# Attention: the square in Newton's step moves from VectorE to ScalarE, for rows and heads

## The chip, the cores and the metric

One Trainium2 chip, one core. The metric is the device time of one execution in microseconds (us). Each engine runs its own list of instructions in order: TensorE (PE) multiplies matrices, VectorE (DVE) and ScalarE (ACT) work on elements, GpSimd (POOL) adds and subtracts, SyncE (SP) issues DMA transfers. They wait for one another through semaphores only, and an instruction whose wait isn't met holds up all that stand behind it on its engine.

## The reference

The input x is 32 sequences of 256 tokens with 288 features, with one condition vector for each sequence. A first layer rotates x in a learned subspace by a 64 x 64 rotation. A second layer is a conditioned transformer block; its attention half is what matters here:

```
def rmsnorm(x, g, d):
    n = jnp.linalg.norm(x, axis=-1, keepdims=True)
    return x / jnp.maximum(n, EPS) * d ** 0.5 * g
...
h = modulate(rmsnorm(x, g1, D), scale_msa, shift_msa)
qkv = h @ qkv_w.T + qkv_b
...
q = rmsnorm(q, qg, HEAD_DIM)
k = rmsnorm(k, kg, HEAD_DIM)
q = q * HEAD_DIM ** (-0.5)
attn = jax.nn.softmax(jnp.einsum('bhqd,bhkd->bhqk', q, k), axis=-1)
o = jnp.einsum('bhqk,bhkd->bhqd', attn, v)
o = o @ proj_w.T + proj_b
x = x + gate_msa[:, None, :] * o
```

D is 288, and there are 16 heads of 18 features. Each batch needs one inverse root for each of its 256 tokens (the "rows"), and one for each token and each head of q and k (the "heads").

## The kernel before, in words

There are three stages: prepare (weights, rotations, modulation; until about 155 us), attention (about 155 to 855 us, the stage of the change), and the MLP (to the end).

**Rounds.** Attention is a software pipeline over the 32 batches. In each round every engine works on several batches at once: on the exponentials and the output of one, the heads of the next, the rows of the one after. Each engine's order is written out by hand in its `body`; `batch(d)` names the batch that stands d away from the round's centre. The middle rounds are a loop of two batches an iteration. The engines' centres are counted differently, so the same batch may be `batch(1)` in one body and `batch(2)` in another.

**The inverse root.** For the rows, DVE takes `ms` out of PSUM (`mean_square`, L1135, 128 x 256). ACT computes ln = Ln(ms) (`root_log`, L1005) and ry = Exp(-ln / 2) (`root_exp`, L1011), which is an estimate of 1/sqrt(ms), and DVE sharpens it by Newton's step rs = ry (1.5 - 0.5 ms ry^2) in three instructions: `root_first` ru = -0.5 ms ry (L1142), `root_second` rv = ru ry (L1148), `root_third` rs = (rv + 1.5) ry (L1154). For the heads there is the same step on 128 x 32 elements, once for each half t of the tokens: `head_sums` (L1207), `head_guard` (hm, L1213), `head_log` (L1033), `head_exp` (hy, L1040), `head_first` (L1221), `head_second` (L1228), `head_third` (L1235), then `head_gain` (L1242) and `head_norm` (L1250, which scales q and k, 128 x 576).

**What follows the roots.** `scaled` (DVE L1160, three tiles) makes h = x1 * scale * rs; `high` (ACT L1019, three) writes its half-precision high part hha and `low` (DVE, L1172 twice and L1175 once) the low part; the third low part, `low(.., 2)` at L1175, releases `qkv` on PE (L1424), with which PE's round begins. The heads go on through `high_halves` (ACT L1051 to L1053), whose first call releases `low_first` on GpSimd (L954, L955) and whose second releases `low_second` on DVE (L1257, L1258), to the transposes `turn` on PE (L1437) and `copy_turned` (DVE L1268). `scores` (PE L1453) gives the exponentials (`exponential`, ACT L972, eight a round, 128 x 1024 each), these give `values` (PE L1465), `heads_out` (ACT L981) copies their output, and sums, reciprocals and a DMA detour lead to `normalised` (DVE L1275), `normalised_high` (ACT L1060), `normalised_low` (DVE L1281), `project` (PE L1477) and `x2_tile` (DVE L1291).

**ACT's order around the change:** exponential 3, `head_log(0)`, `heads_out`, `head_exp(0)`, `normalised_high`, exponential 4, `head_squares`, `root_log`, `heads_out`, `root_exp`, exponential 5, `z_out` (L987), `head_log(1)`, exponential 6, `head_exp(1)`, exponential 7, `high(0)`, `heads_out(2)`, `high_halves(0)`, `high(1)`, `heads_out(3)`, `high(2)`, `high_halves(1)`.

Of the kernel before, what the change touches and what calls it, by code (L numbers as in the profile page):

```python
# [25 lines left out]
ALU = mybir.AluOpType  # L26
ACT = mybir.ActivationFunctionType
# [16 lines left out]
RS = 256.0  # L44
# [738 lines left out]
def attention(nc, io, dram, keep, sems):  # L783
    with ExitStack() as ctx:
# [3 lines left out]
        def sem(name):  # L788
            return sems.enter_context(nc.semaphore(name))
# [54 lines left out]
        qkv_sb, hss_sb, hm_sb, hr_sb, qkn_sb, low_sb = [  # L844
            sem(n + "_a") for n in ("qkv_sb", "hss_sb", "hm_sb", "hr_sb", "qkn_sb", "low_sb")]
        hnewton = [sem("hnewton0"), sem("hnewton1")]
        rec_sb, om_sb, ol_sb = sem("rec_sb"), sem("om_sb"), sem("ol_sb")
        added, stk_sb = sem("added"), sem("stk_sb")
        sums_in, rec_out, recs_in = sem("sums_in"), sem("rec_out"), sem("recs_in")
# [116 lines left out]
        def on_scalar(act, basis, head):  # L966
# [34 lines left out]
            def root_log(m):  # L1001
# [2 lines left out]
                act.wait_ge(ms_sb, at(m, 1, 1))  # L1004
                nc.scalar.activation(ln[:], ms[:], ACT.Ln, scale=RS * RS).then_inc(ln_sb, 1)  # L1005

            def root_exp(m):
                if m is None:
                    return
                act.wait_ge(ln_sb, at(m, 1, 1))  # L1010
                nc.scalar.activation(ry[:], ln[:], ACT.Exp, scale=-0.5).then_inc(ry_sb, 1)  # L1011
# [23 lines left out]
            def head_exp(m, t):  # L1035
                if m is None:
                    return
                c = slice(32 * t, 32 * t + 32)
                act.wait_ge(hln_sb, at(m, 2, t + 1))
                nc.scalar.activation(hy[:, c], hln[:, c], ACT.Exp, scale=-0.5).then_inc(hy_sb, 1)  # L1040
# [14 lines left out]
            def normalised_high(m):  # L1055
                if m is None:
                    return
                act.wait_ge(om_sb, at(m, 1, 1))
                wait(act, pj_mm, at(m, 3, 0))
                nc.scalar.activation(oh[:], OT2[:], ACT.Copy).then_inc(oh_sb, 1)  # L1060

            def body(batch, centre):
                if fixed(centre, B):
                    head(0)
                exponential(batch(-1), 2)
                squares(batch(1), 1)
                if fixed(centre, -1):
                    basis(8)
                    basis(10)
                exponential(batch(-1), 3)  # L1070
                head_log(batch(0), 0)
                heads_out(batch(-1), 0)
                head_exp(batch(0), 0)
                normalised_high(batch(-2))
                exponential(batch(-1), 4)
                head_squares(batch(0), 1)
                root_log(batch(1))
                heads_out(batch(-1), 1)
                root_exp(batch(1))
                exponential(batch(-1), 5)  # L1080
                if fixed(centre, B):
                    head(1)
                z_out(batch(2))
                if fixed(centre, -2):
                    basis(4)
                    basis(6)
                head_log(batch(0), 1)
                exponential(batch(-1), 6)
                head_exp(batch(0), 1)
                exponential(batch(-1), 7)  # L1090
                high(batch(1), 0)
                heads_out(batch(-1), 2)
                high_halves(batch(0), 0)
                high(batch(1), 1)
                heads_out(batch(-1), 3)
                high(batch(1), 2)
                if fixed(centre, -1):
                    basis(12)
                    basis(14)
                high_halves(batch(0), 1)  # L1100
                exponential(batch(0), 0)
                head_squares(batch(1), 0)
                exponential(batch(0), 1)
                squares(batch(2), 0)
                if fixed(centre, B):
                    head(2)
# [12 lines left out]
        def on_vector(dve, basis, head):  # L1119
# [17 lines left out]
            def root_first(m):  # L1137
                if m is None:
                    return
                dve.wait_ge(ry_sb, at(m, 1, 1))  # L1140
                dve.wait_ge(ms_sb, at(m, 1, 1))
                nc.vector.scalar_tensor_tensor(ru[:], ms[:], -0.5 * RS * RS, ry[:], ALU.mult, ALU.mult).then_inc(newton, 1)  # L1142

            def root_second(m):
                if m is None:
                    return
                dve.wait_ge(newton, at(m, 2, 1))
                nc.vector.tensor_tensor(rv[:], ru[:], ry[:], ALU.mult).then_inc(newton, 1)  # L1148

            def root_third(m):  # L1150
                if m is None:
                    return
                dve.wait_ge(newton, at(m, 2, 2))
                nc.vector.scalar_tensor_tensor(rs[:], rv[:], 1.5, ry[:], ALU.add, ALU.mult).then_inc(rs_sb, 1)  # L1154

            def scaled(m, k):
# [58 lines left out]
            def head_first(m, t):  # L1215
                if m is None:
                    return
                c = slice(32 * t, 32 * t + 32)
                dve.wait_ge(hy_sb, at(m, 2, t + 1))
                dve.wait_ge(hm_sb, at(m, 2, t + 1))  # L1220
                nc.vector.scalar_tensor_tensor(hu[:, c], hm[:, c], -0.5 * RS * RS, hy[:, c], ALU.mult, ALU.mult).then_inc(hnewton[t], 1)  # L1221

            def head_second(m, t):
                if m is None:
                    return
                c = slice(32 * t, 32 * t + 32)
                dve.wait_ge(hnewton[t], at(m, 3, 1))
                nc.vector.tensor_tensor(hv[:, c], hu[:, c], hy[:, c], ALU.mult).then_inc(hnewton[t], 1)  # L1228

            def head_third(m, t):  # L1230
                if m is None:
                    return
                c = slice(32 * t, 32 * t + 32)
                dve.wait_ge(hnewton[t], at(m, 3, 2))
                nc.vector.scalar_tensor_tensor(hr[:, c], hv[:, c], 1.5, hy[:, c], ALU.add, ALU.mult).then_inc(hnewton[t], 1)  # L1235

            def head_gain(m, t):
                if m is None:
                    return
                c = slice(32 * t, 32 * t + 32)  # L1240
                dve.wait_ge(hnewton[t], at(m, 3, 3))
                nc.vector.tensor_tensor(hr2[:, c], hr[:, c], gv[:, t].rearrange("p a h -> p (a h)"), ALU.mult).then_inc(hr_sb, 1)  # L1242

            def head_norm(m, t):
# [49 lines left out]
            def body(batch, centre):  # L1294
                copy_turned(batch(0), 1)
                kv_out(batch(1), 0)
                copy_turned(batch(0), 2)
                add_x(batch(2), 0)
                add_x(batch(2), 1)
                if fixed(centre, -2):  # L1300
                    basis(9)
                    basis(11)
                copy_turned(batch(0), 3)
                head_sums(batch(1), 0)
                qk_out(batch(1), 1)
                head_guard(batch(1), 0)
                normalised(batch(-1))
                if fixed(centre, B - 1):
                    head(0)
                head_first(batch(1), 0)  # L1310
                head_second(batch(1), 0)
                kv_out(batch(1), 1)
                mean_square(batch(2))
                normalised_low(batch(-1))
                if fixed(centre, B - 1):
                    head(1)
                head_sums(batch(1), 1)
                root_first(batch(2))
                head_guard(batch(1), 1)
                head_third(batch(1), 0)  # L1320
                root_second(batch(2))
                head_gain(batch(1), 0)
                root_third(batch(2))
                head_norm(batch(1), 0)
                scaled(batch(2), 0)
                head_first(batch(1), 1)
                scaled(batch(2), 1)
                x2_tile(batch(-1), 0)
                head_second(batch(1), 1)
                scaled(batch(2), 2)  # L1330
                head_third(batch(1), 1)
                head_gain(batch(1), 1)
                low(batch(2), 0)
                head_norm(batch(1), 1)
                low(batch(2), 1)
                low(batch(2), 2)
                x2_tile(batch(-1), 1)
                x2_tile(batch(-1), 2)
                low_second(batch(1))
                reciprocals(batch(0))  # L1340
                if fixed(centre, -2):
                    basis(13)
                    basis(15)
                qk_out(batch(2), 0)
                copy_turned(batch(1), 0)
# [682 lines left out]
```

## Time and profile before

| | us |
|---|---|
| median of 3 runs | 1321.22 |
| lowest, highest | 1319.32, 1334.16 |
| the profiled execution's own time | 1321.63 |
| its span in the trace | 1319.9 |
| mean granted TensorE clock | 0.987 of full speed |

The span is what the trace shows from the first to the last instruction; 1.73 us lie around it. The profile comes from one execution. Busy times are those of instructions, and neighbours on one engine overlap a little, so the distance from one start to the next says more than a duration. "Idle before" is the time in which the engine waited, with what released it.

### The profile page before, as it was taken

What the parts mean: (1) busy time and instruction counts of PE and PEld (TensorE: products, weight loads), DVE (VectorE), ACT (ScalarE), POOL (GpSimd) and SP (SyncE); (2) the same over time, 40 slices, a digit from 0 to 9 for tenths busy, and PEclk for the clock granted to TensorE, in tenths of its full rate; (3) what the DMA queues carried; (4) which work ended last, traced back from release to release, by engine and by line L of the source; (5) the groups of instructions that cost most, each with busy time, mean ns of one, the idle gap of its engine ahead of it and who ended that gap; (6) DMA issues with size and microseconds to landing.
All of it is one profiled execution on the core that took longest, in us unless ns stands there. A gap on an engine that the chain in (4) does not pass through costs nothing.

```text
span 1319.9 us, 33576 instructions
## 1 busy us (share of the span) xinstructions
PE 1244.9 (94%) x11835; PEld 711.1 (54%) x11835; DVE 1028.9 (78%) x2358; ACT 886.5 (67%) x1760; POOL 301.6 (23%) x342
## 2 busy tenths in 40 slices
PE   8899878999999999999999999799999999999997
PEld 5788535555555555555555555454444444444443
DVE  4688568889998999999898998676676766666763
ACT  4577257878787787878777787756556565556562
POOL 3378111111221111122111111102121122121121
PEclk9899988999999999999999999999999999999999
DMA  8532112322313232232323222221211111211111
GB/s 171 154 87 60 30 49 73 94 95 84 112 65 117 76 100 88 88 102 74 117 66 110 83 75 83 68 68 45 88 45 45 44 44 47 84 44 44 44 45 37
DMA packets 71034, 100.44 MB, mean 76 GB/s; under 512 B 20153, under 2 KB 48985, under 8 KB 70873
## 3 DMA queue, kind: packets, MB, share of 16 engines
q1 hardware_dynamic: 70968, 99.57, 24.6%
q8 instruction: 42, 0.69, 0.2%
q14 instruction: 24, 0.19, 0.0%
HBM read 57.06 MB, written 23.07 MB: 61 GB/s over the span
## 4 chain that ended last, share of the span: by engine, by line
PE 81%; DVE 8%; issue 3%; DMA 3%; ACT 2%; SPq 1%; POOL 1%; DVEq 0%; ACTq 0%; POOLq 0%
PE scores L1833 17%; PE ring L1424 9%; PE ring L1477 8%; PE heads_out L1465 8%; PE scores L1846 7%; PE heads_out L1846 7%; PE ring L1437 5%; PE scores L1453 4%; PE scores L613 3%; PE ring L1859 2%; PE ring L1406 2%; PE ring L1394 1%; DVE x2s L1291 1%; PE scores L650 1%; PE ring L1870 1%
## 5 line engine op out<-in xcount | busy, mean ns | idle before, releaser
L972 ACT ACTIVATE pt<-scores 128x1024 f32<-128x1024 f32 x256 | 263.4, 1031 | 144.1 <-PE scores L1453 142.6
L1650 ACT ACTIVATE g<-scores,b1s 128x512 f32<-128x512 f32 x144 | 98.4, 686 | 124.3 <-PE scores L1833 123.6
L1424 PE MATMUL ring<-wh,hha 128*128 128x432 f16 x384 | 135.0, 352 | 29.7 <-DVE hha L1175 28.4
L1763 DVE CAST gh<-g 128x512 f16<-128x512 f32 x144 | 71.2, 494 | 112.9 <-ACT g L1650 112.4
L1833 PE MATMUL scores<-hh,wh 128*128 128x512 f16 x432 | 150.8, 379 | 2.7 <-DVE hh L1753 2.1
L1465 PE MATMUL heads_out<-pt,va 128*32 128x256 f32 x2048 | 137.9, 387 | 2.4 <-ACT OT L981 2.4
L1765 DVE TENSOR_TENSOR pt<-g,gh 128x512 f16<-128x512 f32 x144 | 115.5, 802 | 4.9
L1833 PE MATMUL scores<-hl,wh 128*128 128x512 f16 x288 | 109.2, 379 | 0.0
L1833 PE MATMUL scores<-hh,wl 128*128 128x512 f16 x288 | 109.2, 379 | 0.0
L1477 PE MATMUL ring<-oh,wh 128*128 128x256 f16 x384 | 105.6, 275 | 1.9 <-DVE ol L1281 1.9
L1477 PE MATMUL ring<-ol,wh 128*128 128x256 f16 x384 | 104.7, 273 | 0.0
L1477 PE MATMUL ring<-oh,wl 128*128 128x256 f16 x384 | 104.7, 273 | 0.0
L954 POOL TENSOR_TENSOR stk<-qk,stk 128x288 f16<-128x288 f32 x32 | 33.0, 1032 | 276.2 <-ACT stk L1053 276.2
L1453 PE MATMUL scores<-qT,kT 64*128 64x256 f16 x1024 | 90.3, 272 | 3.2 <-ACT pt L972 2.2
L1424 PE MATMUL ring<-wl,hha 128*128 128x432 f16 x256 | 89.8, 351 | 0.0
L1424 PE MATMUL ring<-wh,hla 128*128 128x432 f16 x256 | 89.7, 350 | 0.0
L943 POOL TENSOR_TENSOR sqa<-sq 128x256 f32<-128x256 f32 x32 | 23.3, 728 | 279.6 <-ACT sq L996 279.6
L1437 PE MATMUL ring<-id,stk 128*128 128x128 f16 x1024 | 74.9, 222 | 9.7 <-DVE stk L1258 7.3
L1465 PEld LDWEIGHTS heads_out<-pt,va 128*32 128x32 f32 x2048 | 54.1, 109 | 55.5 <-issue 30.1
L1437 PEld LDWEIGHTS ring<-id,stk 128*128 128x128 f16 x1024 | 58.9, 99 | 36.5 <-issue 36.0
L1424 PEld LDWEIGHTS ring<-wh,hha 128*128 128x128 f16 x384 | 37.7, 98 | 69.1 <-issue 28.8
L1833 PEld LDWEIGHTS scores<-hh,wh 128*128 128x128 f16 x432 | 42.2, 98 | 53.9 <-DVE hh L1753 2.4
(268 smaller groups left out, 3110.2 us busy)
## 6 DMA issues: line engine op xcount, KB each, us to landing
recs<-recs_d SPq DMA_DIRECT2D x128, 128.0 KB, 2.7
xs<-x_in SPq DMA_DIRECT2D x32, 384.0 KB, 3.3
x1k<-x SPq DMA_DIRECT2D x32, 384.0 KB, 2.9
x_d<-x2s SPq DMA_DIRECT2D x32, 384.0 KB, 2.4
y_out<-ys SPq DMA_DIRECT2D x32, 256.0 KB, 2.8
Gb<-G SPq DMA_DIRECT2D x64, 96.0 KB, 3.0
xp<-x_d SPq DMA_DIRECT2D x8, 768.0 KB, 4.8
pt<-x_d SPq DMA_DIRECT2D x8, 768.0 KB, 4.7
```

The source lines that it names most:

```text
L613: mm = nc.tensor.matmul(o, BD[:, q], XY[:, q].rearrange("p e n -> p (e n)"), start=True, stop=True)
L972: nc.scalar.activation(pt[hp % 4][:].rearrange("p e k t -> p (e k t)"), SP[hp % 2][:].rearrange("p e n -> p (e n)"), ACT.Exp).then_inc(p_s ...
L1424: mm = nc.tensor.matmul(o[:, 0:432], x[p][:, k, 128 * t:128 * t + 128], w[:, k, c], start=(n == 0), stop=(n == 6))
L1437: mm = nc.tensor.transpose(o[:, n * T + 128 * t:n * T + 128 * t + 128], stk[:, t, hd:hd + 2, :].rearrange("p h d -> p (h d)"), id16[:])
L1453: mm = nc.tensor.matmul(SP[hp % 2][:, e, kt * T:kt * T + T], kT[r, hp, kt * 128:kt * 128 + 128], qT[r, hp, :], start=True, stop=True)
L1465: mm = nc.tensor.matmul(OP[32 * j:32 * j + 32, 0:T], va[m[1] % 2][:, kt, hd, :], pt[hd // 2 % 4][:, hd % 2, kt, :], start=(kt == 0), stop= ...
L1477: mm = nc.tensor.matmul(o[:, 0:T], w[:, g, c], x[:, g], start=(n == 0), stop=(n == 11))
L1650: nc.scalar.activation(g[j % 3][:], H1[j % 3][:], ACT.Gelu_apprx_tanh, bias=b1[:, j:j + 1], scale=1.0 / WS).then_inc(g_sb, 1)
L1763: nc.vector.tensor_copy(gh[:, j], g[j % 3][:]).then_inc(gh_sb, 1)
L1765: nc.vector.tensor_tensor(gl[:, j], g[j % 3][:], gh[:, j], ALU.subtract).then_inc(gl_sb, 1)
L1833: mm = nc.tensor.matmul(H1[j % 3][:], w[:, k, c], x[:, k], start=(n == 0), stop=(n == 6))
L1846: mm = nc.tensor.matmul(Y[k][:], w[:, j, c], x[:, j], start=(j == 0 and n == 0), stop=(j == MT - 1 and n == 2))
```

## The change

ACT gets two new steps, each an ACTIVATE with Square: `root_square` right behind `root_exp` (ru = ry^2, 128 x 256) and `head_square` right behind each `head_exp` (hu = hy^2, 128 x 32). Each waits for the semaphore of the instruction before it. On DVE `root_first` becomes rv = -0.5 ms ru and `root_second` becomes rs = (rv + 1.5) ry; the old second step, rv = ru * ry, is gone, and so for the heads. `root_first` and `head_first` now wait for the squares.

```diff
+            def root_square(m):
+                if m is None:
+                    return
+                act.wait_ge(ry_sb, at(m, 1, 1))
+                nc.scalar.activation(ru[:], ry[:], ACT.Square).then_inc(ry2_sb, 1)
+
+            def head_square(m, t):
+                if m is None:
+                    return
+                c = slice(32 * t, 32 * t + 32)
+                act.wait_ge(hy_sb, at(m, 2, t + 1))
+                nc.scalar.activation(hu[:, c], hy[:, c], ACT.Square).then_inc(hy2_sb, 1)
...
                 head_exp(batch(0), 0)
+                head_square(batch(0), 0)
...
                 root_exp(batch(1))
+                root_square(batch(1))
...
                 head_exp(batch(0), 1)
+                head_square(batch(0), 1)
...
-                dve.wait_ge(ry_sb, at(m, 1, 1))
+                dve.wait_ge(ry2_sb, at(m, 1, 1))
                 dve.wait_ge(ms_sb, at(m, 1, 1))
-                nc.vector.scalar_tensor_tensor(ru[:], ms[:], -0.5 * RS * RS, ry[:], ALU.mult, ALU.mult).then_inc(newton, 1)
+                nc.vector.scalar_tensor_tensor(rv[:], ms[:], -0.5 * RS * RS, ru[:], ALU.mult, ALU.mult).then_inc(newton, 1)
...
-                nc.vector.tensor_tensor(rv[:], ru[:], ry[:], ALU.mult).then_inc(newton, 1)
...
-                dve.wait_ge(hy_sb, at(m, 2, t + 1))
+                dve.wait_ge(hy2_sb, at(m, 2, t + 1))
                 dve.wait_ge(hm_sb, at(m, 2, t + 1))
-                nc.vector.scalar_tensor_tensor(hu[:, c], hm[:, c], -0.5 * RS * RS, hy[:, c], ALU.mult, ALU.mult).then_inc(hnewton[t], 1)
+                nc.vector.scalar_tensor_tensor(hv[:, c], hm[:, c], -0.5 * RS * RS, hu[:, c], ALU.mult, ALU.mult).then_inc(hnewton[t], 1)
...
-                nc.vector.tensor_tensor(hv[:, c], hu[:, c], hy[:, c], ALU.mult).then_inc(hnewton[t], 1)
...
                 root_first(batch(2))
                 head_guard(batch(1), 1)
-                head_third(batch(1), 0)
                 root_second(batch(2))
                 head_gain(batch(1), 0)
-                root_third(batch(2))
                 head_norm(batch(1), 0)
...
                 head_second(batch(1), 1)
                 scaled(batch(2), 2)
-                head_third(batch(1), 1)
                 head_gain(batch(1), 1)
```

The semaphore counts that the later steps wait for are adjusted to two increments a step. Nothing else in the kernel changes.

## Rows read from the trace of the kernel before

**Rows 1.** The page's busy time of each engine: us, share of the span, instructions

```profile
PE 1244.9 (94%) x11835; PEld 711.1 (54%) x11835; DVE 1028.9 (78%) x2358; ACT 886.5 (67%) x1760; POOL 301.6 (23%) x342
```

**Rows 2.** Windows of one round: stretch, busy us of each engine, granted clock

```profile
489.80:498.30 8.50, 8.50 (x101) 5.18 (x102) 7.79 (x24) 8.50 (x19) 0.53 (x1) 1.00 0.06 15
...
480.00:501.08 21.08, 20.19 (x220) 11.99 (x219) 19.29 (x45) 16.55 (x33) 4.22 (x4) 1.00 0.27 92
```

**Rows 3.** Timeline of ScalarE in one round: start us, us, instruction, idle before it

```profile
484.24 1.02 ACT L972 ACTIVATE pt<-scores 128x1024 f32<-128x1024 f32 x1 [4.37 <-PE scores L1453]
...
489.81 0.24 ACT L1040 ACTIVATE hy<-hln 128x32 f32<-128x32 f32 x1
489.93 1.06 ACT L1060 ACTIVATE oh<-OT 128x1024 f16<-128x1024 f32 x1
...
492.93 0.44 ACT L1011 ACTIVATE ry<-ln 128x256 f32<-128x256 f32 x1
493.23 1.04 ACT L972 ACTIVATE pt<-scores 128x1024 f32<-128x1024 f32 x1
...
498.30 0.51 ACT L1019 ACTIVATE hha<-h,ab 128x256 f16<-128x256 f32 x1
```

**Rows 4.** Waits of all engines from 300 to 800 us: total us, times, longest

```profile
PE ring L1424 <- DVE hha L1175: 14.4, 24, 0.8
```

**Rows 5.** Timeline of VectorE in the round of group 3

```profile
490.08 0.30 DVE L1221 SCALAR_TENSOR_TENSOR hu<-hm,hy 128x32 f32<-128x32 f32 x1 [0.34 <-ACT hy L1040]
...
490.95 0.31 DVE L1199 SCALAR_TENSOR_TENSOR qk<-ring,bq 128x144 f32<-128x144 f32 x1 [0.34 <-PE ring L1424]
...
493.67 0.41 DVE L1142 SCALAR_TENSOR_TENSOR ru<-ms,ry 128x256 f32<-128x256 f32 x1
...
494.19 0.42 DVE L1148 TENSOR_TENSOR rv<-ru,ry 128x256 f32<-128x256 f32 x1
...
498.27 0.75 DVE L1250 TENSOR_TENSOR qk<-qk,hr 128x576 f32<-128x576 f32 x1
498.95 0.92 DVE L1172 SCALAR_TENSOR_TENSOR hla<-h,ab,hha 128x256 f16<-128x256 f32 x1
499.89 0.84 DVE L1175 SCALAR_TENSOR_TENSOR hha<-h,ab,hha 32x256 f16<-32x256 f32 x1
```

**Rows 6.** Timeline of ScalarE in a round without exponentials

```profile
157.55 0.42 ACT L1005 ACTIVATE ln<-ms 128x256 f32<-128x256 f32 x1 [1.92 <-DVE ms L1135]
158.00 0.42 ACT L1011 ACTIVATE ry<-ln 128x256 f32<-128x256 f32 x1
```

**Rows 7.** Timeline of TensorE in the round of group 3

```profile
495.05 0.39 PE L1453 MATMUL scores<-qT,kT 64*128 64x256 f16 x4
```

**Rows 8.** Timeline of VectorE in the first round

```profile
201.72 0.64 DVE L1172 SCALAR_TENSOR_TENSOR hla<-h,ab,hha 128x256 f16<-128x256 f32 x1 [0.58 <-ACT hha L1019]
```

**Rows 9.** Timeline of GpSimd, the first round and the round of group 3

```profile
201.38 0.71 POOL L954 TENSOR_TENSOR stk<-qk,stk 128x288 f16<-128x288 f32 x1 [8.92 <-ACT stk L1053]
202.05 0.90 POOL L955 TENSOR_TENSOR stk<-qk,stk 128x288 f16<-128x288 f32 x1
...
498.50 1.09 POOL L954 TENSOR_TENSOR stk<-qk,stk 128x288 f16<-128x288 f32 x1 [8.17 <-ACT stk L1053]
499.55 0.90 POOL L955 TENSOR_TENSOR stk<-qk,stk 128x288 f16<-128x288 f32 x1
```

**Rows 10.** Line L1175, the last low half: duration ns, first and last start

```profile
L1175 DVE SCALAR_TENSOR_TENSOR hha<-h,ab,hha x32: 474/840/842, 161.9 to 816.3; 32x256 f16<-32x256 f32 x32
```

**Rows 11.** Windows after long gaps of TensorE, columns as in group 2

```profile
200.00:203.50 3.50, 1.93 (x16) 0.68 (x16) 2.26 (x5) 3.00 (x9) 1.57 (x2) 0.50 0.00 0
...
836.00:840.00 4.00, 1.70 (x25) 1.20 (x22) 2.77 (x6) 0.74 (x2) 0.00 (x0) 1.00 0.55 203
```

**Rows 12.** The chain that ended last, the same seven products twice: start us, us

```profile
203.54 2.70 PE ring L1424 x7
...
247.06 1.45 PE ring L1424 x7
```

More of the change, by code:

```diff
@@ L846, in attention @@
         hnewton = [sem("hnewton0"), sem("hnewton1")]
+        ry2_sb, hy2_sb = sem("ry2_sb"), sem("hy2_sb")
         rec_sb, om_sb, ol_sb = sem("rec_sb"), sem("om_sb"), sem("ol_sb")
@@ L1146, in root_second @@
                     return
-                dve.wait_ge(newton, at(m, 2, 1))
-                nc.vector.tensor_tensor(rv[:], ru[:], ry[:], ALU.mult).then_inc(newton, 1)
[L1150 to L1153, printed above, removed]
+                dve.wait_ge(newton, at(m, 1, 1))
                 nc.vector.scalar_tensor_tensor(rs[:], rv[:], 1.5, ry[:], ALU.add, ALU.mult).then_inc(rs_sb, 1)
@@ L1226, in head_second @@
                 c = slice(32 * t, 32 * t + 32)
-                dve.wait_ge(hnewton[t], at(m, 3, 1))
-                nc.vector.tensor_tensor(hv[:, c], hu[:, c], hy[:, c], ALU.mult).then_inc(hnewton[t], 1)
[L1230 to L1234, printed above, removed]
+                dve.wait_ge(hnewton[t], at(m, 2, 1))
                 nc.vector.scalar_tensor_tensor(hr[:, c], hv[:, c], 1.5, hy[:, c], ALU.add, ALU.mult).then_inc(hnewton[t], 1)
@@ L1240, in head_gain @@
                 c = slice(32 * t, 32 * t + 32)
-                dve.wait_ge(hnewton[t], at(m, 3, 3))
+                dve.wait_ge(hnewton[t], at(m, 2, 2))
                 nc.vector.tensor_tensor(hr2[:, c], hr[:, c], gv[:, t].rearrange("p a h -> p (a h)"), ALU.mult).then_inc(hr_sb, 1)
```

## The prediction

> **What bounds the kernel now.** I read the page first: TensorE is busy for 94% of the span, VectorE for 78%, ScalarE for 67% [rows 1]. These are averages over three stages, and all edits lie in attention, so I went to one of its steady rounds. The second window in the group is one round of 21.08 us; its columns are length, busy us of PE, weight loads, DVE, ACT, POOL, then granted clock. PE has 20.19 us, DVE 19.29, ACT 16.55. Read so, DVE is close to the bound and ACT has 4.5 us to spare, which speaks for the change. The first window says otherwise: from 489.80 to 498.30, where all three new squares go, ACT is busy 8.50 us of 8.50 [rows 2]. ACT's spare time lies in one piece, the 4.37 us before the first exponential at 484.24 [rows 3], and no square goes there.
>
> What PE waits for stands in the waits: between 300 and 800 us it waited 24 times, 14.4 us in all, for L1175 on DVE, the last low half: 0.60 us a round, the largest PE wait there [rows 4]. PE's round begins with the products that L1175 releases, so the end of L1175 is the round's clock; I call it E. In the round shown E is 499.89 + 0.84 = 500.73 [rows 5].
>
> Two lines reach E. On DVE, from 490.95 (where it waited for PE) no instruction had to wait up to 500.73 [rows 5]. On ACT, the second `high` runs from 498.30 to 498.81 [rows 3], and the low half that needs it starts at 498.95 [rows 5]. ACT's line has 0.14 us of slack. So E has two lines of almost one length, and the change shortens one and lengthens the other.
>
> **What goes from DVE.** `root_second` (0.42 us; its successor follows about 0.33 behind its start, since neighbours overlap) and one step of 128 x 32 in each head. Behind 490.95 lie the row's 0.33 and two small steps at about 0.1 each: some 0.5 us a round. It counts only if DVE stays the later line.
>
> **What ACT gets.** Each square reads what the instruction just before it wrote, so it can't overlap it. A round without exponentials has such a pair: ln starts at 157.55, takes 0.42, and the dependent Exp starts at 158.00, so 0.03 behind its end [rows 6].
> - `head_square` for t = 0: `head_exp` starts at 489.81, takes 0.24, and its unrelated successor starts 0.12 later [rows 3]. With the square between, the successor starts 0.24 + 0.03 + 0.12 = 0.39 later. That is 0.27 more. An operation of this size costs what its like costs; Square has no row at 128 x 32, and I take Exp's.
> - `root_square`: `root_exp` starts at 492.93, takes 0.44, and the next exponential follows at 493.23, 0.30 later [rows 3]. With the square it comes 0.44 + 0.03 + 0.30 later: 0.47 more.
> - `head_square` for t = 1: as the first, 0.27.
>
> Together ACT is 1.01 us later from `high(0)` on, with no idle in front to absorb it [rows 2]. Bounds: without the three pipeline waits it would be 0.30 + 2 x 0.12 = 0.54; with 0.1 us of extra delay at each wait 1.3. I take 1.01, since the pair of group 6 is the same situation.
>
> By the Trainium skill (ScalarE: Activation LUTs, What ACT_TABLE_LOAD costs), an ACTIVATE with immediates takes 186 ns + 0.833 ns an element, and back-to-back ones overlap by 93 ns: an estimate of 306 ns for the row and 120 for each head, 0.55 us a round. The pair of group 6 doesn't overlap, since the second reads the first's output. The same page's Rules for kernel authors send multiplications to VectorE, against this change.
>
> **What DVE waits for then.** `root_first` wants ry^2: 492.93 + 0.27 + 0.44 + 0.03 + 0.44 + 0.03 = 494.14, against its start at 493.67 [rows 5]. 0.47 us of new idle there, which takes back about all that the removed instructions give. `head_first` for t = 1 waits some 0.4 us more. For t = 0, `head_first` moves from 490.08 to about 490.35, and the instruction behind it waits for PE until 490.95 anyway [rows 5]: nothing. DVE reaches `head_norm(1)` at about 498.6 instead of 498.27 and ends it at about 499.35, before the moved ACT results arrive. So ACT becomes the one later line.
>
> **What PE asks of ACT on the way.** The exponential at 493.23 then ends at 493.23 + 0.74 + 1.04 = 495.01, and PE's step that needs it started at 495.05 [rows 7]. It just fits. The last `values` and the three `project` don't come later.
>
> **From ACT to E, with GpSimd between.** The second `high` ends at 498.81 + 1.01 = 499.82; taken alone, low halves at the old distance (498.95 to 500.73, 1.78 us) would give E at 499.85 + 1.78 = 501.63, which is 0.90 later. But 0.92 and 0.84 us are long for these two: in the first round L1172 took 0.64 [rows 8]. The difference is GpSimd. Its two steps run while these low halves do, and each low half ends 0.28 behind the GpSimd step that lies beside it (499.59 to 499.87, 500.45 to 500.73; first round 202.09 to 202.36) [rows 5, 8, 9]. So E is set by GpSimd's end + 0.28. GpSimd's pair takes 1.95 us from 498.50 to 500.45, its first step held by `head_norm(1)` up to 499.02, and 1.57 us where nothing held it (201.38 to 202.95) [rows 9]. It starts when `high_halves(0)` is done, 1.01 later, at 499.51. By then `head_norm(1)` is over, so it takes 1.57 and ends at 501.08, and E is 501.36: 0.63 later than before. PE's gap grows from 0.60 to about 1.2 us, and everything behind E (x2 tiles, transposes, the next first exponential) keeps its distance to it, so the next round starts 0.63 later and nothing is won back.
>
> **The sum.** L1175 runs 32 times, the last at 816.3 [rows 10]; two of these come before the first exponentials, which leaves 30 rounds. 29 x 0.63 = 18.3. The first round goes by ACT too, without GpSimd's give-back but with idle before the first head: 0.47 + 0.27 = 0.74. The two rounds before and the last one, with ACT half empty, I put at 0.3 together. That is 19.3 us on the profiled execution's 1321.63: 1340.9. Its time is 0.4 above the median, so the forecast for the median is 1340.5, slower by 1.5%.
>
> **The rivals.**
> - *GpSimd gives nothing back.* If `head_norm(1)` comes late enough to hold GpSimd as now (my margin is 0.15 us), E moves by 0.90: 30 x 0.90 = 27, 1348.5. For it: the thin margin. Against it: DVE is relieved of 0.2 us ahead of it. Chance 0.20.
> - *Squares overlap like neighbours.* ACT is later by 0.54 only; then E moves by 0.54 + 0.03 - 0.14, less GpSimd's give-back of 0.28, so 0.15 a round, 4.5 us: 1325.5. This is what the skill's overlap would give, too. Against it: group 6. Chance 0.08.
> - *DVE stays the later line (the other side).* If ACT's results still arrive in time, E comes earlier by the 0.5 us that DVE loses, until PE's wait of 0.60 is used up: 30 x 0.5 = 15, 1306. It decides at ACT's slack of 0.14 us before L1172: the squares would have to cost less than 0.14 in place of 1.01. For it: DVE's 19.29 of 21.08 us, and no DVE idle behind 490.95. Against it: ACT's window without idle. Chance 0.05.
> - *The clock falls.* After PE's two idle pieces of the first round the granted clock was 0.50 of full (1.2 GHz rather than 2.4) from 200.00 to 203.50 [rows 11], and the seven products at L1424 took 2.70 us where they take 1.45 at the full clock [rows 12]. If the longer gap brought that in each round: 30 x (0.63 + 1.25) = 56, 1377. Against it: from 836 to 840 PE was busy for 1.70 us of 4 and the clock stayed at 1.00 [rows 11], and the new gap is a single one of 1.2 us among full work. Chance 0.04.
>
> **How the numbers follow.** The forecast has 0.63. Its own range, by the bounds on ACT's delay (0.54 leaves 0.15 a round, 1.3 gives 0.9), is narrower around the value from group 6: 0.45 to 0.75 a round, 1335 to 1345. The range also takes in the first rival and stops short of the other three, 0.17 in all: 1331 to 1350. A measurement of this kernel can tell about 1% from no change, 1308 to 1334.4. Faster by over 1% is the DVE rival, 0.05. Within 1% are the overlap rival and a small tail of the forecast, 0.09. The rest, 0.86, is slower by over 1%.
>
> **What would show it.** In the changed profile: a round of about 21.7 us; ACT's idle still one piece before the first exponential; each square starting 0.03 behind the end of its Exp; idle on DVE before L1142's and the second L1221's place, released by ACT's squares; DVE idle before the first L1172 of the pair late in the round, released by `high`; GpSimd's first step at 0.7 rather than 1.09 us; PE's wait for L1175 at 1.2 us a round. It is wrong if PE's wait for L1175 shrinks, if GpSimd's first step stays at 1.09 us with E 0.9 later, or if the clock leaves 1.00 in the steady rounds.

## The result and the profile after

The change made the kernel slower, as forecast: 1343.52 us median against 1323.81 (four executions each), ratio 1.0147 with a 95% interval of 1.0108 to 1.0186. The profiled execution has a span of 1340.6 us against 1319.9.

The page of the kernel after, the line that answers to [rows 1]:

```profile
PE 1253.1 (93%) x11835; PEld 715.5 (53%) x11835; DVE 1001.0 (75%) x2262; ACT 911.3 (68%) x1856; POOL 292.7 (22%) x342
```

VectorE has 28 us less, ScalarE 25 us more, and TensorE 8 us more at almost the same share. The page alone would call this an even trade.

One steady round after the change, in two windows (columns as in [rows 2]: length, busy us of PE, weight loads, DVE, ACT, POOL, granted clock):

```profile
501.50:510.00 8.50, 8.05 (x100) 4.72 (x99) 7.62 (x19) 8.44 (x20) 0.00 (x0) 1.00 0.00 0
...
494.88:516.56 21.68, 20.26 (x220) 12.07 (x219) 18.40 (x42) 17.32 (x36) 3.88 (x4) 1.00 0.27 89
```

The round is 21.68 us long (the next 21.72, 21.70 in the mean) where it was 21.08. DVE does 0.89 us less in it. In the first window, which has the second and the third square, ACT is still busy all but 0.06 us.

The waits of all engines from 300 to 800 us, answering to [rows 4] (total us, times, longest):

```profile
DVE hv L1232 <- ACT hu L1019: 20.3, 45, 0.6
PE ring L1425 <- DVE hha L1186: 15.4, 23, 0.7
...
DVE hla L1183 <- ACT hha L1033: 15.2, 23, 0.7
...
PE heads_out L1466 <- ACT OT L982: 10.2, 23, 0.5
...
DVE rv L1159 <- ACT ru L1012: 8.8, 23, 0.6
```

Before, L1175 was the one large wait of PE, 0.60 us a round. Now PE waits 0.67 us a round for the same instruction (its line is L1186 here) and another 0.44 for `heads_out` on ACT. DVE waits for the squares (20.3 and 8.8 us) and for `high` (15.2 us in 23 rounds, 0.66 each). Before, in the same 500 us, DVE waited 7.3 us for the first head's estimate, 0.4 for `high`, and not at all for the row.

ACT's timeline in that round, answering to [rows 3]. L1054 and L1025 are the Exp of a head and of the row, L1019 and L1012 the new squares, L1033 `high`:

```profile
494.88 1.02 ACT L973 ACTIVATE pt<-scores 128x1024 f32<-128x1024 f32 x1 [4.22 <-PE scores L1454]
...
500.45 0.24 ACT L1054 ACTIVATE hy<-hln 128x32 f32<-128x32 f32 x1
500.72 0.23 ACT L1019 ACTIVATE hu<-hy 128x32 f32<-128x32 f32 x1
500.86 1.04 ACT L1074 ACTIVATE oh<-OT 128x1024 f16<-128x1024 f32 x1
...
503.85 0.41 ACT L1025 ACTIVATE ry<-ln 128x256 f32<-128x256 f32 x1
504.29 0.42 ACT L1012 ACTIVATE ru<-ry 128x256 f32<-128x256 f32 x1
504.62 1.00 ACT L973 ACTIVATE pt<-scores 128x1024 f32<-128x1024 f32 x1
...
509.93 0.50 ACT L1033 ACTIVATE hha<-h,ab 128x256 f16<-128x256 f32 x1
...
516.56 1.02 ACT L973 ACTIVATE pt<-scores 128x1024 f32<-128x1024 f32 x1 [4.22 <-PE scores L1454]
```

Each square starts 0.03 behind the end of its Exp. The successor of the first starts 0.41 behind the Exp's start (before 0.12), that of the row's 0.77 (before 0.30). Counted from the round's first exponential, the second `high` starts at 509.93 - 494.88 = 15.05 against 498.30 - 484.24 = 14.06 before: 0.99 later.

DVE, answering to [rows 5]:

```profile
504.74 0.43 DVE L1159 SCALAR_TENSOR_TENSOR rv<-ms,ru 128x256 f32<-128x256 f32 x1 [0.35 <-ACT ru L1012]
...
507.23 0.19 DVE L1232 SCALAR_TENSOR_TENSOR hv<-hm,hu 128x32 f32<-128x32 f32 x1 [0.31 <-ACT hu L1019]
...
510.57 0.55 DVE L1183 SCALAR_TENSOR_TENSOR hla<-h,ab,hha 128x256 f16<-128x256 f32 x1 [0.67 <-ACT hha L1033]
511.24 0.73 DVE L1186 SCALAR_TENSOR_TENSOR hha<-h,ab,hha 32x256 f16<-32x256 f32 x1
```

It idles 0.35 before the row's first step and 0.31 before the second head's, and 0.67 before L1183. Of the two low halves that it runs beside GpSimd's steps, the first takes 0.55 and the second 0.73.

GpSimd, answering to [rows 9], and the one PE instruction that waits newly:

```profile
510.12 0.72 POOL L955 TENSOR_TENSOR stk<-qk,stk 128x288 f16<-128x288 f32 x1 [9.11 <-ACT stk L1067]
510.80 0.90 POOL L956 TENSOR_TENSOR stk<-qk,stk 128x288 f16<-128x288 f32 x1
```

```profile
508.95 1.07 PE L1466 MATMUL heads_out<-pt,va 128*32 128x256 f32 x16 [0.45 <-ACT OT L982]
```

GpSimd's first step is back from 1.09 to 0.72 us. The pair starts at 15.24 us of the round (before 14.26, so 0.98 later) and ends at 511.70. The end of L1186, the moment E of the prediction, is 511.97: 0.27 behind GpSimd, and at 17.09 us of the round against 16.49 before. E is 0.60 later, and the round is longer by that.

### The profile page after: what moved, and what is told of

It reads as the page before. It is cut to its first block, busy times and chain, and to the rows that moved or that the text cites. A ratio compares the mean times of both kernels' runs of the same rounds, so it can differ in the third digit from the quotient of the medians.

```text
span 1340.6 us, 33537 instructions
## 1 busy us (share of the span) xinstructions
PE 1253.1 (93%) x11835; PEld 715.5 (53%) x11835; DVE 1001.0 (75%) x2262; ACT 911.3 (68%) x1856; POOL 292.7 (22%) x342
## 4 chain that ended last, share of the span: by engine, by line
PE 61%; ACT 17%; issue 9%; DVE 7%; DMA 3%; SPq 1%; ACTq 1%; POOL 1%; DVEq 0%; POOLq 0%
PE scores L1834 16%; PE scores L1847 7%; PE heads_out L1847 7%; PE ring L1425 6%; ACT pt L973 6%; PE ring L1438 4%; PE scores L613 3%; PE heads_out L1466 3%; PE ring L1478 2%; PE ring L1860 2%; PE scores L1454 2%; PE ring L1407 2%; ACT hha L1033 2%; ACT OT L982 2%; DVE x2s L1295 2%
## 5 line engine op out<-in xcount | busy, mean ns | idle before, releaser
L973 ACT ACTIVATE pt<-scores 128x1024 f32<-128x1024 f32 x256 | 259.9, 1016 | 140.4 <-PE scores L1454 139.0
L955 POOL TENSOR_TENSOR stk<-qk,stk 128x288 f16<-128x288 f32 x32 | 23.0, 720 | 305.0 <-ACT stk L1067 305.0
L1454 PEld LDWEIGHTS scores<-qT,kT 64*128 64x128 f16 x1024 | 37.1, 94 | 65.3 <-issue 36.9
```

Source lines behind the costliest of these rows:

```text
L973: nc.scalar.activation(pt[hp % 4][:].rearrange("p e k t -> p (e k t)"), SP[hp % 2][:].rearrange("p e n -> p (e n)"), ACT.Exp).then_inc(p_s ...
L1454: mm = nc.tensor.matmul(SP[hp % 2][:, e, kt * T:kt * T + T], kT[r, hp, kt * 128:kt * 128 + 128], qT[r, hp, :], start=True, stop=True)
```

## The experiments

Nine kernels ran. Executions of one kernel differ by up to some 16 us (the last section says where part of it arises), so beside each ratio stands the length of the steady round, read from the starts of the first exponentials in the trace. In each trace most of the middle rounds agree within 0.05 us (heads only has 21.23 and 21.31 in turn, of which the mean stands). The stage is the time from the first round's first exponential to the last one's, 31 rounds. It holds odd rounds too: in every trace two to six, apart from the first and the last, are 0.3 to 1.9 us longer than the steady one. In each of them VectorE idles (0.1 to 2.0 us) before the step that reads the reciprocals, which a DMA brings. In the steady ones it doesn't idle there. One such wait, in a round of 22.73 us in heads only:

```profile
261.27 1.23 DVE L1278 TENSOR_TENSOR OT<-recs,OT 128x1024 f32<-128x1024 f32 x1 [1.71 <-DMA recs<-recs_d]
```

So differences of a few us between stages are not all the doing of an edit.

| kernel | steady round, us | stage, us | ratio to before, 95% interval |
|---|---|---|---|
| before | 21.08 | 653.0 | 1 |
| the change | 21.70 | 672.7 | 1.0147 (1.0108 to 1.0186) |
| rows only | 21.14 | 655.1 | 1.0001 (0.9970 to 1.0032) |
| heads only | 21.27 | 661.9 | 1.0022 (0.9992 to 1.0053) |
| squares on ACT, DVE as before | 21.70 | 672.3 | 1.0129 (1.0061 to 1.0197) |
| DVE's two steps, no squares | 20.71 | 645.4 | 0.9896 (0.9836 to 0.9957) |
| Exp(-ln) for the square | 21.24 | 658.8 | 1.0051 (1.0016 to 1.0085) |
| the change, GpSimd later | 21.96 | 679.0 | 1.0226 (1.0161 to 1.0292) |
| before, GpSimd later | 21.19 | 655.3 | 1.0007 (0.9970 to 1.0044) |
| before, one x2 tile later | 20.71 | 644.6 | 0.9906 (0.9874 to 0.9939) |
| the change, one x2 tile later | 21.70 | 674.4 | 1.0160 (1.0106 to 1.0214) |

The last two rows are one experiment.

**Each half of the change alone.** Rows only:

```diff
                 root_exp(batch(1))
+                root_square(batch(1))
...
                 root_second(batch(2))
                 head_gain(batch(1), 0)
-                root_third(batch(2))
                 head_norm(batch(1), 0)
```

with the row's steps as in the change; heads only has the two `head_square` calls and the heads' two steps, and the row as before.

> Only the rows' square goes to ScalarE; the heads keep their three steps on VectorE. My theory (the end of L1175 follows ScalarE through GpSimd's pair, and the pair is given back 0.4 us once head_norm(1) is over when it starts): ScalarE later by 0.47 us, GpSimd's first step starts 0.47 later, at about the end of head_norm(1), pair 1.57 to 1.65 long; the round longer by 0.1 to 0.2 us (about 21.2 to 21.3), the kernel by 3 to 6 us. Rival (each square costs what it adds to ScalarE, so the costs of the parts add up to the whole): 0.47 of 1.01, so 0.29 us a round and 9 us.

> Only the heads' squares go to ScalarE; the rows keep their three steps. My theory: ScalarE later by 0.54 us, E later by about 0.15 us a round, the kernel slower by 3 to 6 us, so that the two halves together cost about half of the whole change. Rival (costs add): 0.54 of 1.01, so 0.33 us a round and 10.5 us.

The rounds are longer by 0.06 and 0.19 us, together 0.25, where the whole change costs 0.62. The costs don't add up, so the rival falls. The times of whole executions couldn't tell: both intervals contain 1. The stage of heads only is 8.9 us longer, more than 30 rounds of 0.19, since its odd rounds add 4.7 us and those of the kernel before 1.7. GpSimd and DVE in rows only:

```profile
474.49 0.72 POOL L955 TENSOR_TENSOR stk<-qk,stk 128x288 f16<-128x288 f32 x1 [8.61 <-ACT stk L1060]
475.17 0.90 POOL L956 TENSOR_TENSOR stk<-qk,stk 128x288 f16<-128x288 f32 x1
```

```profile
473.87 0.75 DVE L1252 TENSOR_TENSOR qk<-qk,hr 128x576 f32<-128x576 f32 x1
474.95 0.55 DVE L1174 SCALAR_TENSOR_TENSOR hla<-h,ab,hha 128x256 f16<-128x256 f32 x1 [0.32 <-ACT hha L1026]
475.62 0.73 DVE L1177 SCALAR_TENSOR_TENSOR hha<-h,ab,hha 32x256 f16<-32x256 f32 x1
```

`head_norm(1)` (L1252) ends at 474.62, the pair starts 0.13 before that and isn't held: 1.58 us. Some 0.4 us is given back at the first delay of ACT, and only once: rows only puts 0.47 on ACT and pays 0.06. Any further delay on ACT is paid in full: the whole change costs 0.43 more than heads only, for the row's 0.47, and 0.56 more than rows only, for the heads' 0.54. Heads only came out 0.04 above the expectation, rows only 0.04 below its lower end.

**Which side sets the end.** Squares on ACT alone: the kernel before, with the three calls, into tiles that nobody reads.

```diff
+        rq, hq = sb("rq", [R, T]), sb("hq", [128, 2 * 32])
...
+                nc.scalar.activation(rq[:], ry[:], ACT.Square).then_inc(ry2_sb, 1)
...
+                nc.scalar.activation(hq[:, c], hy[:, c], ACT.Square).then_inc(hy2_sb, 1)
```

> ScalarE computes all three squares into tiles that nobody reads; VectorE keeps its three steps from before. My theory (VectorE isn't the later line any more, so its removed instructions are worth nothing): round 21.70 us as in the change, the kernel slower by 18 to 21 us. Rival (VectorE's removed 0.5 us still counts in the change): the round longer than the change's by 0.3 to 0.5 us, the kernel slower by 28 to 35 us.

21.70, the change's round. DVE has its three steps back and it costs nothing:

```profile
504.81 0.54 DVE L1190 SCALAR_TENSOR_TENSOR hla<-h,ab,hha 128x256 f16<-128x256 f32 x1 [0.60 <-ACT hha L1034]
```

It still idles 0.60 before the second low half, and waits for `high` there. `head_norm(1)` ends at 504.20 and GpSimd's pair starts at 504.35, so the pair isn't held here either, without any relief of DVE. What DVE was relieved of in the change is worth nothing in the change.

The other side alone: the change without the three calls, and with

```diff
-                nc.vector.scalar_tensor_tensor(rv[:], ms[:], -0.5 * RS * RS, ru[:], ALU.mult, ALU.mult).then_inc(newton, 1)
+                nc.vector.scalar_tensor_tensor(rv[:], ms[:], -1e-6, ry[:], ALU.mult, ALU.mult).then_inc(newton, 1)
```

and so for the heads. This kernel leaves out Newton's correction; its instructions on VectorE are those of the change.

> No squares; VectorE runs its two steps of the change on the estimate itself, with a constant of -1e-6 in the first, so Newton's correction is left out of the computation and the instructions are those of the change. My theory: head_norm(1) ends before GpSimd's pair starts, the pair takes 1.57 instead of 1.95 us, and the round is shorter by 0.39 us (20.7), the kernel faster by about 12 us. Rival (ScalarE's high, with its 0.14 us of slack before the low half, sets the end): shorter by 0.14 us a round, 4 us. Second rival (VectorE alone sets it): by 0.5 us a round, 15 us.

20.71, shorter by 0.37: my 0.39, not 0.14 and not 0.5. GpSimd and DVE:

```profile
496.00 0.72 POOL L955 TENSOR_TENSOR stk<-qk,stk 128x288 f16<-128x288 f32 x1 [8.17 <-ACT stk L1067]
496.67 0.91 POOL L956 TENSOR_TENSOR stk<-qk,stk 128x288 f16<-128x288 f32 x1
```

```profile
495.13 0.75 DVE L1251 TENSOR_TENSOR qk<-qk,hr 128x576 f32<-128x576 f32 x1
496.45 0.55 DVE L1180 SCALAR_TENSOR_TENSOR hla<-h,ab,hha 128x256 f16<-128x256 f32 x1 [0.58 <-ACT hha L1033]
497.34 0.52 DVE L1183 SCALAR_TENSOR_TENSOR hha<-h,ab,hha 32x256 f16<-32x256 f32 x1 [0.34 <-ACT hha L1033]
```

`head_norm(1)` (L1251) ends at 495.88, before the pair starts. The last low half ends at 497.86, 0.28 behind GpSimd, and it waited 0.34 for the third `high`: GpSimd and ACT now set the end almost together. So VectorE's share of the change is real, 0.37 us a round, but only while ACT is not late.

**What a square costs on ACT.** The change, with the squares taken from ln:

```diff
-                act.wait_ge(ry_sb, at(m, 1, 1))
-                nc.scalar.activation(ru[:], ry[:], ACT.Square).then_inc(ry2_sb, 1)
+                nc.scalar.activation(ru[:], ln[:], ACT.Exp, scale=-1.0).then_inc(ry2_sb, 1)
```

> As the change, but the three squares on ScalarE are Exp(-ln) instead of Square(Exp(-ln/2)): they read ln, not the estimate, and so need no wait for the instruction just before them. (The value is the square up to the rounding of the table.) My theory (0.15 us of each square's price is the wait for its input to leave the pipeline): ScalarE later by 0.54 instead of 1.01 us, E later by 0.15 us a round, the kernel slower by 3 to 6 us against before. Rival (the instruction itself is the price, the wait is free): as the change, 18 to 21 us slower.

21.24, longer than before by 0.16 us. ACT's timeline:

```profile
512.91 0.25 ACT L1052 ACTIVATE hy<-hln 128x32 f32<-128x32 f32 x1
513.03 0.24 ACT L1017 ACTIVATE hu<-hln 128x32 f32<-128x32 f32 x1
...
516.14 0.45 ACT L1023 ACTIVATE ry<-ln 128x256 f32<-128x256 f32 x1
516.45 0.44 ACT L1011 ACTIVATE ru<-ln 128x256 f32<-128x256 f32 x1
516.75 1.05 ACT L973 ACTIVATE pt<-scores 128x1024 f32<-128x1024 f32 x1
```

The second operation starts 0.12 (head) and 0.31 (row) behind the first, though it takes as long as a square. The second `high` starts 14.56 us into the round: 0.50 later than before, where the change has 0.99. So 0.46 of the change's 0.62 us a round comes from the three waits of an instruction for its neighbour's result. Such a pair's overlap is what the prediction's overlap rival assumed, and 0.15 a round was its price. The Trainium skill (ScalarE: Activation LUTs, What ACT_TABLE_LOAD costs) has back-to-back ACTIVATEs overlap by about 93 ns. In the trace these two overlap by somewhat more (0.25 - 0.12 = 0.13 and 0.45 - 0.31 = 0.14), and a square that reads its neighbour's output doesn't overlap it: it starts 0.03 behind its end.

**GpSimd beside the low halves.** One more wait in front of `low_first`, in the change and in the kernel before:

```diff
+                if batch(-1) is not None and batch(0) is not None:
+                    pool.wait_ge(hl_sb, at(batch(0), 1, 1))
                 low_first(batch(-1))
```

> The change, with GpSimd's low_first held back by one more wait until L1186, the last low half, is done. My theory (low halves are stretched by GpSimd's steps beside them): L1183 and L1186 back to 0.48 and 0.47 us, the end of L1186 0.35 us earlier relative to the second high; behind it the x2 tiles and low_second run beside GpSimd's pair and are stretched, and the transposes may wait for GpSimd: between 0.2 us a round faster and 0.8 us slower than the change. If the low halves keep 0.55 and 0.73 us, the stretch isn't GpSimd's doing and the theory falls.

> The kernel before, with the same extra wait for GpSimd. My theory: L1172 0.48 and L1175 0.47 us instead of 0.92 and 0.84, the end of L1175 0.5 us earlier; then GpSimd's pair, some 0.5 us of it after the point at which the transposes were released before, is waited for: between 0.3 us a round faster and 0.8 us slower than before. If the two low halves stay long, the theory falls.

Both low halves are short in both kernels. In the kernel before with the wait:

```profile
516.94 0.48 DVE L1174 SCALAR_TENSOR_TENSOR hla<-h,ab,hha 128x256 f16<-128x256 f32 x1
517.83 0.47 DVE L1177 SCALAR_TENSOR_TENSOR hha<-h,ab,hha 32x256 f16<-32x256 f32 x1 [0.41 <-ACT hha L1021]
...
519.13 0.96 DVE L1259 TENSOR_TENSOR stk<-qk,stk 128x288 f16<-128x288 f32 x1
```

```profile
518.38 0.72 POOL L954 TENSOR_TENSOR stk<-qk,stk 128x288 f16<-128x288 f32 x1 [10.06 <-DVE hha L1177]
519.06 0.72 POOL L955 TENSOR_TENSOR stk<-qk,stk 128x288 f16<-128x288 f32 x1
```

L1174 and L1177 take 0.48 and 0.47 us where the same two took 0.92 and 0.84 [rows 5]. In the round shown GpSimd's second step lies beside `low_second`, whose first step (L1259) takes 0.96 where its like, the second, takes 0.45. The stretch goes where GpSimd goes. The end of the last low half comes 0.40 us earlier in the round (before) and 0.26 (the change), where 0.5 and 0.35 were expected; the last low half now waits for the third `high`, 0.41 us in the row above and 0.19 in the change with the wait. As a remedy it fails: the rounds are longer by 0.11 (before) and 0.26 (the change), since the transposes wait for the stretched step. From 300 to 800 us PE waited for it 18.0 us in 22 rounds with the wait, and 6.6 us in 22 in the kernel before. By the Trainium skill (SBUF — State Buffer, SBUF: two separate sides) a VectorE instruction with two SBUF inputs and a GpSimd instruction that reads SBUF take one shared pair of ports; whichever starts first has it for its whole length, and the other blocks. These rows agree, and so does GpSimd's first step at 1.09 us beside `head_norm(1)` and 0.72 without it. The blocked one isn't late by its whole length, though: it ends some 0.3 us behind the other, where it takes 0.48 alone.

**A version that beats both.** If DVE's only hold on the round is that `head_norm(1)` delays GpSimd, DVE needn't do less; it must come to it earlier.

```diff
                 scaled(batch(2), 1)
-                x2_tile(batch(-1), 0)
                 head_second(batch(1), 1)
...
                 head_norm(batch(1), 1)
+                x2_tile(batch(-1), 0)
                 low(batch(2), 1)
```

> The kernel before, with x2_tile(batch(-1), 0) moved in VectorE's order from before head_second(1) to behind head_norm(1), so that head_norm(1) comes 0.40 us earlier; nothing is removed. My theory (what VectorE can gain is that head_norm(1) no longer holds GpSimd's first step): the pair takes 1.57 instead of 1.95 us, the end of L1175 comes 0.27 to 0.39 us earlier, the round 20.7 to 20.8 us, the kernel faster by 8 to 12 us. Rival (VectorE's line counts by its amount of work, which is the same): no change.

> The change, with the same move of x2_tile(batch(-1), 0). My theory (in the change head_norm(1) is over before GpSimd starts, and ScalarE sets the end): round 21.70 us, unchanged, 18 to 21 us slower than before. Rival (VectorE's order still matters): 21.3 to 21.4 us.

On the kernel before, 1315.01 us against 1330.11, ratio 0.9906: faster by the 0.37 us a round of the experiment without squares, with all the work in place. On the change the move brings nothing: 21.70. GpSimd and DVE in the first:

```profile
501.55 0.72 POOL L954 TENSOR_TENSOR stk<-qk,stk 128x288 f16<-128x288 f32 x1 [8.17 <-ACT stk L1053]
502.22 0.90 POOL L955 TENSOR_TENSOR stk<-qk,stk 128x288 f16<-128x288 f32 x1
```

```profile
500.92 0.75 DVE L1250 TENSOR_TENSOR qk<-qk,hr 128x576 f32<-128x576 f32 x1
501.59 0.48 DVE L1291 SCALAR_TENSOR_TENSOR x2s<-ring,gate,x1k 128x256 f32<-128x256 f32 x1
...
502.89 0.51 DVE L1175 SCALAR_TENSOR_TENSOR hha<-h,ab,hha 32x256 f16<-32x256 f32 x1 [0.35 <-ACT hha L1019]
```

`head_norm(1)` (L1250) ends at 501.67, GpSimd's first step takes 0.72, and the last low half ends at 503.40, again 0.28 behind GpSimd, having waited 0.35 for `high`. Alone this low half takes 0.47, so `high` now allows an end only 0.04 us earlier; more relief of DVE would bring at most that, which is argued and not run.

## Why the prediction was right, point by point

- *E has two lines of almost one length.* Shown: without the squares the round is 0.37 shorter, with the squares alone it is as long as in the change.
- *ACT is 1.01 us later.* Shown: the trace has 0.99 at the second `high`.
- *The wait for the input is part of each square's price.* The forecast took 0.15 us for each, 0.47 in all. Taking the waits away gave back 0.46 us a round.
- *E follows GpSimd by 0.28, and GpSimd gives back 0.38.* Five kernels have it in the rows above (before, the change, rows only, DVE's two steps, the moved tile: 0.27 or 0.28 each), and the halves that don't add up have the 0.4. E came 0.60 later against 0.63 forecast, the round 0.62 longer. Against the rival in which GpSimd gives nothing back the text held that DVE is relieved ahead of `head_norm(1)`. That wasn't what decided: with the squares and all of DVE's work, the pair is short too.
- *PE's gap grows to 1.2 us.* Mis-stated: PE waits 0.67 us for L1186 and 0.44 for `heads_out`. The text said that the last `values` doesn't come later. It checked the exponentials against PE and overlooked that the last `values` also waits for the copy of the group before it, `heads_out(2)` on ACT, which is 1 us later. It cost nothing, since PE's work behind it still ends before E.
- *The sum.* Forecast were 29 rounds at 0.63, the first at 0.74 and 0.3 around them, 19.3 us in all. The stage is longer by 19.7: the 30 later rounds by 18.1 and the first by 1.6. So the first is mis-sized by 0.9 and the others by 0.5 the other way; that the whole came within 0.4 is in part luck. The 0.9 is the clock, whose part in this round the forecast left out. Both traces have one stretch at half the clock (0.50, 1.2 GHz) there, 6.8 us long in both, but in the change's it lies later: from 203.8 to 210.6 us, where before it was 199.9 to 206.7. Windows of the change's trace:

```profile
200.00:203.50 3.50, 1.19 (x20) 0.50 (x16) 2.35 (x8) 3.48 (x9) 0.36 (x1) 1.00 0.00 0
...
206.30:210.00 3.70, 3.70 (x24) 2.50 (x22) 2.00 (x4) 0.00 (x0) 0.00 (x0) 0.50 0.41 150
```

  and the second of them in the trace of the kernel before, whose first is in [rows 11]:

```profile
206.30:210.00 3.70, 3.70 (x42) 2.58 (x41) 2.92 (x6) 0.92 (x2) 0.00 (x0) 0.94 0.43 142
```

  Before, 3.6 us of the slow stretch lay ahead of the seven products that E releases, now 1.2, so more of it falls on the work behind them. The chain that ended last, in the change and then before it (start us, us), has the transposes and the next seven products:

```profile
207.74 1.71 PE ring L1438 x16
209.45 1.93 PE ring L1425 x7
```

```profile
206.24 1.20 PE ring L1437 x16
207.43 1.28 PE ring L1424 x7
```

  They take 0.51 and 0.65 us longer, 1.16 together. E itself came 0.46 later (16.73 us into the round against 16.27). In the kernel before, the slow stretch had made a `values` on the way to it 1.93 us long, where the one before it took 1.07. Taken by GpSimd's end + 0.28, as in the change, E would have been 0.25 earlier there, which is an estimate and makes it 0.71 against the 0.74 forecast. In the steady rounds the clock is 1.00 in both traces, as argued against the clock rival.
- *The rest of the span's 20.7 us* is 1.1 us before the first exponential. Other traces differ there by 8 us (last section), so nothing follows from it.

Not tried: another order of the ACT steps with the squares in it, and the squares on GpSimd.

## What to carry to other kernels

An engine at two thirds of the span can be the full one where the work is put: look at its idle time in the stretch itself, and move work to it only where its idle time lies. A step whose input is its neighbour's output costs its whole length plus the wait for it; computed from an earlier value it cost about half here (0.50 against 0.99 us for three). Before removing work from an engine, ask which of its instructions holds another engine: here the order of two VectorE instructions was worth 0.37 us a round, as much as all the removed ones.

## What the runs showed of the hardware

A low half on VectorE (two SBUF inputs) that began while a GpSimd step ran ended 0.27 to 0.28 us behind that step instead of after its own 0.48, and a GpSimd step that began 0.52 us before the end of a VectorE instruction of that kind stretched from 0.72 to 1.09 us. An overlap of 0.13 us or less held nothing up (rows only, 0.13; the version with the moved tile, 0.12).

The stage before attention is the same list of instructions in all kernels here, but the granted clock from 0 to 155 us was 0.96 in the trace of before, 0.90 in that of the change, and 0.97 and 0.90 in these two (rows only, heads only; columns as above, the clock third from the end):

```profile
0.00:155.00 155.00, 138.60 (x1257) 111.74 (x1257) 105.83 (x407) 90.98 (x275) 83.06 (x136) 0.97 0.42 107
```

```profile
0.00:155.00 155.00, 141.67 (x1221) 114.70 (x1222) 102.56 (x401) 88.58 (x269) 81.63 (x134) 0.90 0.42 103
```

The first exponential came at 183.2 in the first and 190.9 in the second. So some 8 us of an execution's time can arise before attention's rounds. The kernel before alone took from 1318.25 us, at a mean granted clock of 0.990 over the execution, to 1334.45 us, at 0.976, in 59 executions. Small differences are better read from the length of a round than from the median.
